# One order of work for all engines replaced by another in an eight-core cross-attention and mixture-of-experts kernel

**Trace summary.** How to read it: one execution, slowest core, us unless ns; L and a number is a source line. 1 busy time by engine, 2 the same in 40 slices (tenths; PEclk the granted TensorE clock), 3 DMA queues, 4 the chain that set the end, 5 groups by cost and what they waited for, 6 DMA issues and landing times.

```text
span 483.1 us, 7279 instructions; the slowest of 8 cores (478.0 to 483.1 us)
## 1 busy us (share of the span) xinstructions
PE 447.4 (93%) x2580; PEld 163.8 (34%) x2580; DVE 392.3 (81%) x423; ACT 281.2 (58%) x383; POOL 210.8 (44%) x221
## 2 busy tenths in 40 slices
...
GB/s 217 306 256 150 164 142 37 75 1 38 103 170 128 1 15 89 161 0 88 1 66 110 92 86 0 24 87 12 99 67 23 99 75 45 1 0 2 45 32 99
DMA packets 54163, 38.71 MB, mean 80 GB/s; under 512 B 30816, under 2 KB 45280, under 8 KB 54128
## 3 DMA queue, kind: packets, MB, share of 16 engines
...
...
## 4 chain that ended last, share of the span: by engine, by line
PE 53%; DVE 23%; issue 8%; POOL 6%; ACT 6%; DMA 3%; SPq 0%; ACTq 0%; DVEq 0%; POOLq 0%
PE banks L936 13%; PE banks L937 12%; PE banks L938 12%; DVE maxima L857 8%; DVE shared L873 7%; PE banks L1075 5%; PE banks L1085 4%; PE banks L1054 3%; POOL ln_tmp L482 3%; PE banks L1093 2%; ACT shared L676 2%; DMA xT<-xn 2%; DVE stats L896 1%; POOL xn L530 1%; ACT xn L585 1%
## 5 line engine op out<-in xcount | busy, mean ns | idle before, releaser
L857 DVE TENSOR_REDUCE maxima<-banks 128x4 f32<-128x2048 f32 x64 | 146.4, 2287 | 18.3 <-PE banks L1054 17.5
L676 ACT ACTIVATE shared<-banks 128x1024 f32<-128x1024 f32 x128 | 125.9, 1024 | 45.2 <-PE banks L1075 43.5
L873 DVE TENSOR_TENSOR shared<-shared 128x2048 f32<-128x2048 f32 x48 | 115.3, 2408 | 14.3 <-PE banks L1085 7.4
L1075 PE MATMUL banks<-q_stack,k_stack 97*128 97x512 f16 x256 | 73.2, 392 | 15.8 <-ACT shared L676 12.2
L1085 PE MATMUL banks<-shared,v_buf 128*32 128x512 f32 x512 | 66.9, 620 | 0.8 <-ACT shared L676 0.5
L519 POOL TENSOR_TENSOR o_buf<-den_blocks,o_buf 128x512 f32<-128x512 f32 x16 | 31.3, 1956 | 54.0 <-DVE den_blocks L886 49.4
L523 POOL TENSOR_TENSOR o_lo<-o_buf,o_hi 128x512 f16<-128x512 f32 x16 | 22.1, 1381 | 49.4 <-ACT o_hi L691 49.4
L1075 PEld LDWEIGHTS banks<-q_stack,k_stack 97*128 97x128 f16 x256 | 19.6, 98 | 70.3 <-ACT shared L676 38.1
L482 POOL TENSOR_TENSOR ln_tmp<-ln_tmp,minus_half 128x2 f32<-128x2 f32 (+1 forms) x36 | 19.0, 528 | 38.8 <-DVE ln_tmp L754 36.9
L538 POOL TENSOR_TENSOR shared<-shared 128x512 f16<-128x512 f32 x12 | 13.7, 1156 | 41.3 <-ACT shared L731 41.3
L1054 PE MATMUL banks<-k_buf,q_buf 32*128 32x512 f16 x256 | 26.1, 388 | 5.3 <-DVE maxima L857 3.7
...
## 6 DMA issues: line engine op xcount, KB each, us to landing
...
```

The costliest lines, as they stand in the source:

```text
L676: act.activation(probs(s)[:, 2 * pr:2 * pr + 2, :], banks[:, bank:bank + 2, :], ACT.Exp, scale=EXP_SCALE).then_inc(exp_done.sem, 1)
L857: dve.tensor_reduce(maxima[:, HT * g:HT * g + HT, qt], banks[:, bank:bank + HT, :], AX_X, ALU.max)\
L873: dve.tensor_tensor(probs(TT * g), probs(TT * g), probs(n), ALU.add).then_inc(sum_s.sem, 1)
L1075: last = pe.matmul(banks[:, bank + j, :], k_stack[0:STACK + 1, h, P * kt:P * kt + P], q_stack[0:STACK + 1, h, :], start=True, stop=True)
```

**Starting point.**

| | value |
|---|---|
| median of 3 runs | 482.48 us (482.12 to 483.37) |
| profiled execution, own time | 484.91 us |
| span of its slowest core (core 5) | 483.1 us |
| spans of all cores | 478.0 to 483.1 us |
| mean granted TensorE clock of the cores | 0.971 to 0.983 |
| TensorE (PE) busy | 447.4 us (93%) |
| VectorE (DVE) busy | 392.3 us (81%) |
| ScalarE (ACT) busy | 281.2 us (58%) |
| GpSimd (POOL) busy | 210.8 us (44%) |

**Computes.**

```python
h = layernorm(x)                                  # x: (32, 512, 512), no scale or shift
q, k, v = h @ Wq.T + bq, ctx @ Wk.T + bk, ctx @ Wv.T + bv      # 16 heads of 32
p = softmax(q @ k.T / sqrt(32))                   # per head, 512 x 512
x = x + (p @ v) @ Wo.T + bo
h = layernorm(x)
logits = h @ Wg.T + bg                            # 8 experts
gates = softmax(top_k(logits, 2))
hidden = gelu(einsum('nd,erd->enr', h, W1))       # rank 64, 8 experts
eout = 2.0 * einsum('enr,edr->ned', hidden, W2)
x = x + sum(gates * eout[the two chosen experts])
```

**Modification.** The five order strings, and the bank numbers in TensorE's, are replaced; the number of units, and what each computes, stay. The functions that read the strings are as before. The waits follow from the orders and the banks. In batch 0, TensorE now takes the four key rows ahead of the first value row; the loads, the splits of the weights into high and low parts, the places of B, S, PV, DEN and of the projections, and the small units of ScalarE, VectorE and GpSimd move by some places in all batches. The core of the diff:

```diff
 PE_ORDER = """
-KT:0.0@4 VT:0.0@0 KT:0.1@4 KT:0.2@4 KT:0.3@4 VT:0.1@0 XT:0.0@4 XT:0.1@5 VT:0.2@0 XT:0.2@5 XT:0.3@4 VT:0.3@0
-Qa:0.0@5 Qb:0.0@5 B:0.0@0 Qa:0.1@6 Qb:0.1@6 B:0.1@0 Qa:0.2@7 Qb:0.2@7 B:0.2@0 Va:1.0@5 Vb:1.0@5 B:0.3@0 Ka:1.0@4
-Kb:1.0@4 B:0.4@0 Qa:0.3@6 Qb:0.3@6 B:0.5@0 BO:0.0@5 B:0.6@0 Va:1.1@7 Vb:1.1@7 B:0.7@0 Va:1.2@4 Vb:1.2@4 B:0.8@0
-Ka:1.1@7 MT:0.0@6 B:0.9@0 Kb:1.1@7 Va:1.3@5 B:0.10@0 S:0.0@6 Ka:1.2@4 S:0.1@6 B:0.11@0 Kb:1.2@4 Vb:1.3@5
+KT:0.0@4 KT:0.1@4 KT:0.2@4 KT:0.3@4 VT:0.0@0 VT:0.1@0 XT:0.0@4 VT:0.2@0 XT:0.1@4 XT:0.2@5 XT:0.3@6 VT:0.3@0
+Qa:0.0@5 Qb:0.0@5 B:0.0@0 Qa:0.1@4 Qb:0.1@4 B:0.1@0 Qa:0.2@7 Qb:0.2@7 B:0.2@0 Va:1.0@6 Vb:1.0@6 B:0.3@0 Ka:1.0@5
+Kb:1.0@5 B:0.4@0 Qa:0.3@4 Qb:0.3@4 B:0.5@0 BO:0.0@7 B:0.6@0 Va:1.1@5 Vb:1.1@5 B:0.7@0 Va:1.2@6 Vb:1.2@6 B:0.8@0
+MT:0.0@4 Ka:1.1@7 B:0.9@0 Kb:1.1@7 Va:1.3@5 B:0.10@0 S:0.0@6 Ka:1.2@4 S:0.1@6 B:0.11@0 Kb:1.2@4 Vb:1.3@5
...
-B:1.0@0 Qb:1.1@5 S:0.26@6 Qb:1.2@4 S:0.27@0 DEN:0.2@3 S:0.28@6 Va:2.0@5 B:1.1@0 S:0.29@6 PV:0.12@4 PV:0.13@4
...
+S:1.19@6 S:1.20@0 S:1.21@4 S:1.22@6 S:1.23@2 PV:1.8@4 DEN:1.1@1 Ka:3.0@7 S:1.24@2 PV:1.9@4 PV:1.10@4 PV:1.11@4
+S:1.25@2 S:1.26@0 PV:1.12@6 S:1.27@2 S:1.28@4 S:1.29@2 PV:1.13@6 S:1.30@4 S:1.31@2 Kb:3.0@7 PV:1.14@6 PV:1.15@6
+DEN:1.2@0 Qa:2.0@4 Qb:2.0@4 Qa:2.1@6 B:2.0@0 Qb:2.1@6 DEN:1.3@4 Qa:2.2@5 B:2.1@0 Qb:2.2@5 Qa:2.3@4 B:2.2@0
...
 ACT_ORDER = """
-CTh:0.0 PKh:0.0 PKh:0.1 PVh:0.0 CTh:0.1 CTh:0.2 PKh:0.2 CTh:0.3 PKh:0.3 PQh:0.0 PVh:0.1 PVh:0.2 Kh:0.0 Kh:0.1
-NM:0.0 NM:0.1 Kh:0.2 NM:0.2 XTh:0.0 PQh:0.1 XTh:0.1 PVh:0.3 NM:0.3 SM:0.0 XTh:0.2 XTh:0.3 PQh:0.2 PQs:0.1 Kh:0.3
...
-NM:2.0 NH:2.0 NM:2.1 NH:2.1 EX:1.24 NM:2.2 EX:1.25 NM:2.3 EX:1.26 NH:2.2 EX:1.27 CO:1.2 NH:2.3 EX:1.28 EX:1.29
-EX:1.30 EX:1.31 OH:1.1 CO:1.3 Qh:2.0 OH:1.2 Qh:2.1 OH:1.3 Qh:2.2 Qh:2.3 N2:1.0 N3:1.0 N2:1.1 N3:1.1 Vc:3.0
...
+CTh:0.0 PKh:0.0 PKh:0.1 PVh:0.0 CTh:0.1 PKh:0.2 PKh:0.3 PVh:0.1 CTh:0.2 CTh:0.3 PVh:0.2 Kh:0.0 PQh:0.0 Kh:0.1
+Kh:0.2 Kh:0.3 NM:0.0 PQh:0.1 XTh:0.0 NM:0.1 PVh:0.3 NM:0.2 NM:0.3 PQs:0.1 XTh:0.1 XTh:0.2 XTh:0.3 Vc:0.0 PQh:0.2
...
+NM:2.0 NH:2.0 NM:2.1 NH:2.1 NM:2.2 EX:1.24 NM:2.3 EX:1.25 CO:1.2 EX:1.26 NH:2.2 EX:1.27 EX:1.28 NH:2.3 EX:1.29
+EX:1.30 EX:1.31 OH:1.1 CO:1.3 Qh:2.0 Qh:2.1 OH:1.2 Qh:2.2 OH:1.3 Qh:2.3 Kh:3.0 N2:1.0 N2:1.1 N3:1.0 Vc:3.0
...
 DVE_ORDER = """
-CTl:0.0 PKl:0.0 PKl:0.1 BI:0.0 PVl:0.0 CTl:0.1 CTl:0.2 PKl:0.2 CTl:0.3 ST:0.0 PKl:0.3 ST:0.1 ST:0.2 ST:0.3
-MO:0.0 PVl:0.1 PVl:0.2 PQl:0.0 Kl:0.0 Kl:0.1 Kl:0.2 XTl:0.0 XTl:0.1 PVl:0.3 ST:1.0 ST:1.1 XTl:0.2 SL:0.0 XTl:0.3
...
-SUM:1.3 Kl:2.3 SCd:1.0 SUM:1.5 ST:2.0 SUM:1.6 ST:2.1 ST:2.2 ST:2.3 SUM:1.7 MO:2.0 SUM:1.9 SCd:1.1 ST:3.0
-SUM:1.10 SUM:1.11 ST:3.1 ST:3.2 ST:3.3 SUM:1.13 SUM:1.14 SCd:1.2 SUM:1.15 Ql:2.0 MX:2.0 SCd:1.3 MX:2.1 Ql:2.1
...
+CTl:0.0 PKl:0.0 CTl:0.1 PKl:0.1 CTl:0.2 PKl:0.2 PKl:0.3 BI:0.0 PVl:0.0 PVl:0.1 CTl:0.3 ST:0.0 ST:0.1 ST:0.2
+ST:0.3 MO:0.0 PQl:0.0 Kl:0.0 PVl:0.2 Kl:0.1 XTl:0.0 Kl:0.2 PVl:0.3 ST:1.0 Kl:0.3 ST:1.1 XTl:0.1 XTl:0.2 XTl:0.3
...
+Kl:2.3 NG:1.1 SCd:1.0 SUM:1.5 ST:2.0 ST:2.1 SUM:1.6 ST:2.2 ST:2.3 MO:2.0 SUM:1.7 SUM:1.9 SCd:1.1 SUM:1.10
+SUM:1.11 SUM:1.13 ST:3.0 ST:3.1 SUM:1.14 SCd:1.2 SUM:1.15 Ql:2.0 MX:2.0 SCd:1.3 MX:2.1 Ql:2.1 MX:2.2 Ql:2.2
...
 POOL_ORDER = """
-KR:0.0 IV:0.0 PQl:0.1 IV:1.0 PQl:0.2 CTl:1.0 CTl:1.1 CTl:1.2 CTl:1.3 PQl:0.3 XL:1.0 WOl:0.0 W2l:0.0 AB:0.0
-XL:1.1 W1l:0.0 AB:0.1 AB:0.2 AB:0.3 XL:1.2 CTl:2.0 XL:1.3 CTl:2.1 SC:0.0 OL:0.0 AB:1.0 CTl:2.2 AB:1.1 SC:0.1
-OL:0.1 CTl:2.3 SC:0.2 OL:0.2 SC:0.3 OL:0.3 IW:0.0 TL:0.0 TL:0.1 IW:0.1 AB:1.2 TL:0.2 TL:0.3 GL:0.0 GL:0.1 GL:0.2
-GL:0.3 AB:1.3 EA:0.0 EA:0.1 EA:0.2 EA:0.3 CTl:3.0 CTl:3.1 CTl:3.2 CTl:3.3 SC:1.0 OL:1.0 IV:2.0 XL:2.0 XL:2.1
...
+KR:0.0 IV:0.0 PQl:0.1 CTl:1.0 CTl:1.1 PQl:0.2 IV:1.0 CTl:1.2 CTl:1.3 PQl:0.3 WOl:0.0 XL:1.0 W1l:0.0 XL:1.1
+W2l:0.0 XL:1.2 XL:1.3 CTl:2.0 AB:0.0 CTl:2.1 AB:0.1 CTl:2.2 SC:0.0 AB:0.2 SC:0.1 OL:0.0 AB:0.3 CTl:2.3 OL:0.1
+SC:0.2 OL:0.2 SC:0.3 AB:1.0 OL:0.3 IW:0.0 TL:0.0 TL:0.1 IW:0.1 TL:0.2 TL:0.3 AB:1.1 AB:1.2 GL:0.0 GL:0.1 GL:0.2
+GL:0.3 EA:0.0 EA:0.1 EA:0.2 EA:0.3 CTl:3.0 CTl:3.1 AB:1.3 CTl:3.2 SC:1.0 OL:1.0 CTl:3.3 IV:2.0 XL:2.0 XL:2.1
+XL:2.2 XL:2.3 SC:1.1 OL:1.1 SC:1.2 OL:1.2 SC:1.3 AB:2.0 AB:2.1 OL:1.3 IW:1.0 AB:2.2 TL:1.0 TL:1.1 IW:1.1 TL:1.2
...
 SP_ORDER = """
-LC:0.0 LK:0.0 LB:0.0 LK:0.1 LC:0.1 LX:0.0 LV:0.0 LK:0.2 LC:0.2 LK:0.3 LC:0.3 LX:0.1 LX:0.2 LX:0.3 LV:0.1 LQ:0.0
-LV:0.2 LV:0.3 LQ:0.1 LQ:0.2 LI:0.0 LS:0.0 LX:1.0 LC:1.0 LQ:0.3 SKK:0.0 LO:0.0 LR:0.0 L1:0.0 L2:0.0 SKQ:0.0
...
+LC:0.0 LK:0.0 LK:0.1 LI:0.0 LV:0.0 LK:0.2 LC:0.1 LV:0.1 LK:0.3 LC:0.2 LC:0.3 LB:0.0 LV:0.2 LX:0.0 LX:0.1 LX:0.2
+LX:0.3 LV:0.3 LQ:0.0 LQ:0.1 LQ:0.2 LX:1.0 LC:1.0 SKK:0.0 LS:0.0 LQ:0.3 LO:0.0 LR:0.0 L2:0.0 L1:0.0 SKQ:0.0
...
```

More of the change, by code:

```diff
@@ L66 @@
-W2b:3.2@7 W2a:3.3@6 W2b:3.3@6
+PV:0.2@7 S:0.7@2 S:0.8@4 MT:0.1@6 S:0.9@0 PV:0.3@7 S:0.10@4 S:0.11@2 PV:0.4@6 S:0.12@4 S:0.13@0 S:0.14@2
+PV:0.5@6 S:0.15@4 S:0.16@0 PV:0.6@6 DEN:0.0@7 PV:0.7@6 S:0.17@4 Qa:1.0@1 S:0.18@4 S:0.19@2 S:0.20@6 Qb:1.0@1
+S:0.21@4 S:0.22@2 DEN:0.1@7 PV:0.8@6 PV:0.9@6 PV:0.10@6 B:1.0@0 S:0.23@4 Qa:1.1@7 S:0.24@4 Qb:1.1@7 S:0.25@4
+Qa:1.2@2 S:0.26@0 S:0.27@4 Qb:1.2@2 S:0.28@0 DEN:0.2@3 PV:0.11@6 PV:0.12@4 B:1.1@0 Va:2.0@5 S:0.29@6 Vb:2.0@5
+S:0.30@2 Va:2.1@7 S:0.31@2 PV:0.13@4 PV:0.14@4 PV:0.15@4 B:1.2@0 Vb:2.1@7 DEN:0.3@6 Qa:1.3@5 B:1.3@0 Qb:1.3@5
@@ new lines @@
+OP:0.0@7 B:1.4@0 OP:0.1@6 PO:0.0@7 PO:0.1@6 B:1.5@0 OP:0.2@5 PO:0.2@5 OP:0.3@7 PO:0.3@7 B:1.6@0 Ka:2.0@5
+Va:2.2@7 B:1.7@0 Ka:2.1@4 Kb:2.0@5 Vb:2.2@7 B:1.8@0 Kb:2.1@4 MT:1.0@6 Ka:2.2@5 B:1.9@0 Va:2.3@7 Vb:2.3@7
+B:1.10@0 Kb:2.2@5 S:1.0@6 W1a:0.0@4 B:1.11@0 LG:0.0@6 W1b:0.0@4 S:1.1@2 W1a:0.1@6 W1b:0.1@6 B:1.12@0 W1a:0.2@7
+GT:0.0@4 W1b:0.2@7 GB:0.0@5 B:1.13@0 GB:0.1@4 W1a:0.3@6 W1b:0.3@6 GB:0.2@4 GB:0.3@7 B:1.14@0 W2a:0.0@5 S:1.2@6
+W2a:0.1@4 B:1.15@0 W2b:0.0@5 S:1.3@6 W2b:0.1@4 PV:1.0@1 W2a:0.2@6 W2b:0.2@6 S:1.4@4 W2a:0.3@2 S:1.5@6 W2b:0.3@2
@@ new lines @@
+S:1.6@6 Ka:2.3@0 S:1.7@4 Kb:2.3@0 S:1.8@4 S:1.9@2 PV:1.1@1 S:1.10@6 DEN:1.0@5 PV:1.2@1 PV:1.3@1 S:1.11@2
+PV:1.4@6 S:1.12@2 PV:1.5@6 MT:1.1@7 S:1.13@2 S:1.14@0 S:1.15@4 PV:1.6@6 S:1.16@0 S:1.17@4 PV:1.7@6 S:1.18@2
+S:1.19@6 S:1.20@0 S:1.21@4 S:1.22@6 S:1.23@2 PV:1.8@4 DEN:1.1@1 Ka:3.0@7 S:1.24@2 PV:1.9@4 PV:1.10@4 PV:1.11@4
+S:1.25@2 S:1.26@0 PV:1.12@6 S:1.27@2 S:1.28@4 S:1.29@2 PV:1.13@6 S:1.30@4 S:1.31@2 Kb:3.0@7 PV:1.14@6 PV:1.15@6
+DEN:1.2@0 Qa:2.0@4 Qb:2.0@4 Qa:2.1@6 B:2.0@0 Qb:2.1@6 DEN:1.3@4 Qa:2.2@5 B:2.1@0 Qb:2.2@5 Qa:2.3@4 B:2.2@0
@@ new lines @@
+Qb:2.3@4 OP:1.0@6 B:2.3@0 PO:1.0@6 OP:1.1@4 PO:1.1@4 B:2.4@0 OP:1.2@6 OP:1.3@4 PO:1.2@6 PO:1.3@4 Va:3.0@5
+B:2.5@0 Vb:3.0@5 Va:3.1@4 B:2.6@0 Vb:3.1@4 Va:3.2@6 B:2.7@0 Va:3.3@5 Vb:3.2@6 B:2.8@0 Vb:3.3@5 Ka:3.1@6 MT:2.0@7
+B:2.9@0 Kb:3.1@6 W1a:1.0@7 B:2.10@0 S:2.0@4 W1b:1.0@7 LG:1.0@6 S:2.1@4 S:2.2@0 W1a:1.1@2 W1a:1.2@4 W1b:1.1@2
+GT:1.0@3 W1b:1.2@4 GB:1.0@5 GB:1.1@6 B:2.11@0 W1a:1.3@7 W1b:1.3@7 GB:1.2@5 GB:1.3@6 B:2.12@0 W2a:1.0@7 S:2.3@4
+W2a:1.1@6 B:2.13@0 W2b:1.0@7 W2b:1.1@6 B:2.14@0 W2a:1.2@7 W2b:1.2@7 S:2.4@0 PV:2.0@5 S:2.5@2 S:2.6@0 W2a:1.3@4
@@ new lines @@
+S:2.7@6 W2b:1.3@4 S:2.8@6 B:2.15@0 S:2.9@6 PV:2.1@5 PV:2.2@5 S:2.10@6 S:2.11@2 PV:2.3@5 MT:2.1@1 PV:2.4@0
+S:2.12@6 S:2.13@4 S:2.14@2 PV:2.5@0 S:2.15@6 DEN:2.0@5 S:2.16@2 PV:2.6@0 S:2.17@6 S:2.18@2 PV:2.7@0 S:2.19@6
+DEN:2.1@1 S:2.20@4 PV:2.8@7 S:2.21@2 S:2.22@2 S:2.23@4 Qa:3.0@6 Qb:3.0@6 PV:2.9@7 B:3.0@0 PV:2.10@7 S:2.24@4
+PV:2.11@7 B:3.1@0 Qa:3.1@6 S:2.25@4 B:3.2@0 Qb:3.1@6 DEN:2.2@7 B:3.3@0 S:2.26@4 Ka:3.2@6 Qa:3.2@5 B:3.4@0
+Qb:3.2@5 Kb:3.2@6 B:3.5@0 Ka:3.3@7 S:2.27@4 B:3.6@0 Kb:3.3@7 S:2.28@4 B:3.7@0 PV:2.12@5 S:2.29@6 PV:2.13@5
@@ new lines @@
+S:2.30@6 MT:3.0@4 B:3.8@0 Qa:3.3@4 S:2.31@6 Qb:3.3@4 S:3.0@2 PV:2.14@5 S:3.1@2 S:3.2@6 B:3.9@0 PV:2.15@5
+DEN:2.3@7 OP:2.0@5 B:3.10@0 OP:2.1@6 B:3.11@0 PO:2.0@5 PO:2.1@6 OP:2.2@7 B:3.12@0 PO:2.2@7 S:3.3@4 PV:3.0@6
+S:3.4@4 PV:3.1@6 S:3.5@0 S:3.6@4 S:3.7@2 OP:2.3@7 S:3.8@4 PV:3.2@6 B:3.13@0 PV:3.3@6 S:3.9@4 PO:2.3@7 S:3.10@4
+S:3.11@6 S:3.12@4 B:3.14@0 S:3.13@6 S:3.14@4 S:3.15@6 B:3.15@0 PV:3.4@5 PV:3.5@5 MT:3.1@4 PV:3.6@5 DEN:3.0@3
+PV:3.7@5 S:3.16@0 S:3.17@6 S:3.18@4 S:3.19@0 PV:3.8@2 S:3.20@4 S:3.21@6 S:3.22@0 PV:3.9@2 DEN:3.1@3 PV:3.10@2
@@ new lines @@
+S:3.23@0 S:3.24@4 LG:2.0@6 S:3.25@0 W1a:2.0@7 S:3.26@4 S:3.27@0 PV:3.11@2 PV:3.12@3 PV:3.13@3 W1a:2.1@2 S:3.28@4
+W1b:2.0@7 W1a:2.2@6 S:3.29@0 S:3.30@4 W1b:2.1@2 S:3.31@0 W1b:2.2@6 DEN:3.2@5 GT:2.0@1 PV:3.14@3 PV:3.15@3
+DEN:3.3@0 GB:2.0@1 GB:2.1@6 GB:2.2@7 GB:2.3@4 W1a:2.3@3 W1b:2.3@3 OP:3.0@2 OP:3.1@0 PO:3.0@2 PO:3.1@0 OP:3.2@3
+PO:3.2@3 OP:3.3@1 PO:3.3@1 W2a:2.0@3 W2b:2.0@3 T:3.0@2 W2a:2.1@0 W2a:2.2@7 T:3.1@1 W2b:2.1@0 T:3.2@5 T:3.3@4
+W2a:2.3@1 W2b:2.2@7 LG:3.0@0 W1a:3.0@2 W2b:2.3@1 W1a:3.1@0 W1b:3.0@2 W1b:3.1@0 GT:3.0@4 W1a:3.2@5 GB:3.0@0
@@ L67 @@
+GB:3.1@6 GB:3.2@7 GB:3.3@1 W1b:3.2@5 W1a:3.3@0 W1b:3.3@0 W2a:3.0@6 W2a:3.1@5 W2a:3.2@7 W2a:3.3@3 W2b:3.0@6
+W2b:3.1@5 W2b:3.2@7 W2b:3.3@3
 """
 ACT_ORDER = """
-CTh:0.0 PKh:0.0 PKh:0.1 PVh:0.0 CTh:0.1 CTh:0.2 PKh:0.2 CTh:0.3 PKh:0.3 PQh:0.0 PVh:0.1 PVh:0.2 Kh:0.0 Kh:0.1
```

(28 more changed lines are left out.)

99 lines of the change are left out of this document (24 added, 75 removed).

**Outcome.** The kernel now needs 3.2% more time.

| | before | after |
|---|---|---|
| median | 482.93 us (4 runs) | 507.74 us (4 runs, two of them disturbed); 498.8 us over the undisturbed ones (498.2, 498.8 and 499.5) |
| profiled execution, own time | 484.91 us | 499.49 us |
| spans of the eight cores | 478.0 to 483.1 us | 492.5 to 497.7 us |
| TensorE busy on the slowest core | 447.4 us | 452.4 us |

The ratio of after to before is 1.032 (95% interval 1.026 to 1.037), some 15 us slower.

What follows compares the result with a forecast made beforehand. The prediction took TensorE to bound the kernel, with only its idle time and clock able to change. Its terms, -2 - 1 + 1 = -2 us, gave 480.5 us, between 474 and 488.

Steps and rivals of the forecast that it cites:

- TensorE sets the end, and only its idle time and clock can change: Whole kernel: TensorE is busy nearly all of most stretches; only order changes, so the sum comes from its idle time and clock.
- A gain of 2 us between 200 and 240 us, because the moments of batch 2 come one sum earlier: 200 to 240 us: moments about 2.3 us earlier shorten TensorE's waits for exponentials queued behind a late normalization; 2 us gained.
- 7.6 us of idle time: 200 to 240 us: TensorE's idle time before the change, taken as the largest hole; 2 us of it expected back.
- A loss of 1 us at the start, from running all key rows first: First 40 us: all key rows run first, the second context tile loads later; 1 us charged for one wait.
- A gain of 1 us between 360 and 400 us: 360 to 400 us: TensorE idles 4.8 us; the new mix of scores, maxima and values was given 1 us gain.
- Elsewhere TensorE waits little, so moves there should cancel: All other stretches: TensorE waits little there, so moved units should cancel; no gain or loss counted.
- The strongest way to a slower kernel that the forecast named: Holes merely move, second and third key row wait 2 to 3 us each, clock dips again: 487 us; slower's chance 0.34.

**Why the prediction was wrong.**

**The outcome.** The new order made the kernel 3.2% slower (1.026 to 1.037), about 15 us, where 2 us faster were forecast. The main cause, in a stretch of the first batch that took 40.4 us instead of 30.4: two small VectorE operations, a subtraction for the low part of the gate weights (L813) and the negation of the row maxima (L864), came to stand under GpSimd operations of 4.07 and 4.06 us and were held until these ended, 3.4 us instead of 0.2 us each. TensorE, which needs what they and the operations behind them give, stood 3.9 and 3.4 us and ran at half clock for 3.4 us after the first hole and 3.4 or 6.8 us after the second. This is shown from both sides: moving the small subtraction one place forward took the changed kernel from about 498.8 to 492.3 us, since both collisions were then gone; moving the second GpSimd operation behind the negation took it to 493.3 us; and a single swap that puts one such collision into the old order made it 1.2% slower (488.0 us). Within one execution of a variant, three cores on which the first collision happened to miss took 35.3 to 36.2 us for this stretch, the five others 40.1 to 41.4. With both collisions gone the stretch still took 32.5 us, so they account for 8 of its 10 us; the rest is a transfer that comes late (see the loads below).

**How it is read.** The record of a VectorE operation includes the time in which it is held. 128x32 elements in 3.36 us, against 0.17 to 0.18 us wherever GpSimd was idle, and an end that falls on the end of GpSimd's operation (71.56 and 71.52 us), are the sign. Which operations are held is not a matter of size: in the traces of five of the kernels measured here (the two compared, the one with the small subtraction moved, the old order with one collision, and the one with two weight loads swapped), all 129 of the L864 operations that started under a running GpSimd operation were held, by one of about 1 us as by one of 4 us. The row maxima, which read PSUM, were not held: 2.29 us at 46.80 us in the kernel before, while a 4.06 us GpSimd operation ran from 46.34 us. The held ones read SBUF only, but that alone does not do it: the layer norm statistics (L830 and L896), with one input in SBUF, kept their 0.68 us in all 389 such cases. The Trainium skill, page "SBUF — State Buffer", section "SBUF: two separate sides", says that VectorE and GpSimd share a pair of SBUF ports as an exclusive lock: a VectorE operation in a two-port mode, or with two SBUF inputs while the GpSimd operation reads SBUF, and a GpSimd operation exclude each other for a whole instruction. The trace agrees for two SBUF inputs (L813, 3.37 us). L864 has one and was held too (3.36 us); by that rule it would have to run in a two-port mode, which no trace here shows.

**TensorE sets the end, and only its idle time and clock can change: right.** The number of matmuls stayed at 2580, and in the stretch of the first batch idle time and half clock account for the loss (6.4 + 3.4 of 10.0 us).

**A gain of 2 us between 200 and 240 us, because the moments of batch 2 come one sum earlier: wrong, it cost 6.5 us.** From the second half of the scores of batch 1 to the query projection of batch 2 the same units took 34.5 us instead of 28.0. The moments did come earlier, by 3.1 us against the scores, but this put more of GpSimd's small layer norm steps, and of the subtractions behind them, under VectorE's sums, which read two SBUF inputs. Timeline of after, core 6:

```profile
216.61 2.29 DVE L873 TENSOR_TENSOR shared<-shared 128x2048 f32<-128x2048 f32 x1
216.84 2.94 POOL L482 TENSOR_TENSOR ln_tmp<-ln_tmp,minus_half 128x4 f32<-128x4 f32 x1 [0.84 <-DVE ln_tmp L754]
...
224.78 5.41 DVE L873 TENSOR_TENSOR shared<-shared 128x2048 f32<-128x2048 f32 x2
...
225.40 5.80 POOL L530 TENSOR_TENSOR xn<-xn 128x512 f16<-128x512 f32 x2 [1.59 <-ACT xn L603]
228.13 0.81 ACT L585 ACTIVATE xn<-x_buf,ln_tmp 128x512 f32<-128x512 f32 x1 [1.45 <-POOL xn L530]
228.85 1.00 ACT L676 ACTIVATE shared<-banks 128x1024 f32<-128x1024 f32 x1
229.91 1.89 PE L1075 MATMUL banks<-q_stack,k_stack 97*128 97x512 f16 x4 [3.74 <-ACT shared L676]
```

The first step took 2.94 us instead of 1.02 us, two subtractions 5.80 us where one alone takes 1.16 us; the normalization waits for them, the exponential behind it, and TensorE 3.74 us. Such holds were there before the change too, but fewer: the eight steps of batch 2 took 2.4 us on six of the eight cores and the first two subtractions 3.6 to 3.8 us, where after the change they took 6.4 and 5.8 us on all eight. Core 6 of the kernel before:

```profile
209.22 1.02 POOL L482 TENSOR_TENSOR ln_tmp<-ln_tmp,minus_half 128x4 f32<-128x4 f32 x1 [0.56 <-DVE ln_tmp L754]
...
214.24 3.77 POOL L530 TENSOR_TENSOR xn<-xn 128x512 f16<-128x512 f32 x2 [2.06 <-ACT xn L603]
```

Two more things were misread. The forecast went by the slowest core, on which the steps and subtractions were already held (4.6 and 5.9 us) and which needed 34.1 us for this stretch; the median of the eight was 29.7 us with 3.4 us idle, so there was not 7.6 us of idle time to win from. And the new order of TensorE no longer has the second half of a key projection between these scores. With both collisions of the start gone, three exponentials put ahead of the waiting normalizations brought 2.6 us more; putting that half projection back between the scores as well, with two weight loads swapped, cut this stretch from 32.6 to 31.0 us, by less half clock, and brought the kernel to within 0.6% (0.1 to 1.0) of the old one. One exponential alone ahead changed nothing: the wait went on to the next. No run takes the holds of GpSimd themselves away, so their share of this loss is read from the traces and not shown by an experiment; the 6 us of idle time that remain here, against 3.4 us before, stay unexplained in part.

**A loss of 1 us at the start, from running all key rows first: about right, though the two profiles seem to deny it.** By them the query projection of batch 0 ended at 53.0 us instead of 53.4. But in the profiled execution of the kernel before the granted clock was 0.81 for 7 to 15 us in this stage, on all eight cores, which costs up to 15.1 x 0.19 = 2.9 us (an estimate). The old order with one collision put in, whose swap lies behind this stage and whose clock did not fall in it, began the first score for the maxima at 35.7 us (median of the cores), the nine kernels with the new order at 36.4 to 37.9 us. That is a loss of 0.7 to 2.1 us, from a single trace of the old order. The second key row waited for its weights as feared, 0.4 to 3.1 us on the eight cores.

**A gain of 1 us between 360 and 400 us: not to be seen by itself.** From the last score of batch 2 to the output projection of batch 3 TensorE took 76.1 us instead of 79.8, but two small units fewer fall into this stretch, and some 2 us of it had been lost just before; all that lies behind batch 1 together gained 2.0 us (245.5 instead of 247.6).

**Elsewhere TensorE waits little, so moves there should cancel: the step that failed most.** The forecast put the stretch from 40 to 80 us at nothing, since TensorE waited so little in it before; it cost the 10.0 us of the first batch. A stretch without idle time has no gain to offer but all to lose, and what a new order does there is not seen in waits of the old one, but in which short operation comes to stand beside which long one. The strongest way to a slower kernel that the forecast named was moved holes and one more dip of the clock, 487 us: right in kind, too small by 12 us, and put in the load stage ahead of this stretch.

**Was it the loads?** The new order also starts the load of the first expert weights at 47 to 51 us instead of 32 to 37 us. Swapping it ahead of its neighbour changed nothing while the collisions were there (498.2 us). With them gone late transfers are the next bound: at the first score of batch 0 that uses the maxima TensorE waits 1.3 to 3.9 us for their transfer, and 0 to 2.6 us with the swap. What that is worth in time stays open, as the intervals overlap (1.011 to 1.024 without, 1.004 to 1.020 with).
